# Routing of a mixture of experts: half 0's weight matching placed inside half 1's LayerNorm, and unread GpSimd products between half 1's first row transfers

### Which function is being tuned?

```python
x = x + 0.5 * ffn(layernorm(x))      # pass 0
x = x + mixer(layernorm(x))          # state-space layer, scanned over the sequence
x = x + 0.5 * ffn(layernorm(x))      # pass 1

def ffn(x):                          # x: 2048 tokens x 256
    probs = softmax(x @ Wr.T)        # 64 experts
    w, idx = top_k(probs, 8)
    w = w / sum(w)
    combine[t, idx] += w
    h = silu(x @ Wg[e]) * (x @ Wu[e])        # 96 wide, for each expert e
    out = einsum('eti,eih,te->th', h, Wd, combine)
```

### Which lines change?

Half 1's LayerNorm on VectorE takes the 24 matching steps of half 0 in between its parts (pass 0 only; three stay ahead). Transfers 1 to 11 of half 0 wait for matching steps, transfers 12, 13 and 14 for half 1's exponential, mask and ranks, and the other 49 follow. Ahead of each of the first 24 transfers of half 1, in both passes, GpSimd multiplies 128x320 elements into a place that nobody reads, and waits for it.

```diff
-        def layernorm_dve(e, r, streams, b=None):
+        def layernorm_dve(e, r, streams, b=None, beside=lambda first, last: None):
             runs = [(r + i, x) + LN_TILES[i] for i, x in enumerate(streams)]
+            beside(3, 9)
...
                 ins.then_inc(e_xc.sem, 1)
+            beside(9, 15)
...
                 e.reciprocal(rstd[:, :], std[:, :]).then_inc(e_rstd.sem, 1)
+            beside(15, 18)
...
-            layernorm_dve(e, r, half_streams(h))
+            def first_match(first, last):
+                for i in range(first, last):
+                    match_dve(e, 0, 0, i)
+
+            if g == 1:
+                layernorm_dve(e, r, half_streams(h), None, first_match)
+                first_match(18, 3 * TOPK)
+            else:
+                layernorm_dve(e, r, half_streams(h))
...
-            for i in range(3 * TOPK if h == 0 else 0):
+            for i in range((3 if g == 0 else 3 * TOPK) if h == 0 else 0):
                 match_dve(e, g, h, i)
...
+        e_un = ev("e_un")
+
+        def unread_pool(e, n):
+            e.tensor_tensor(xn1[:, 0, 0:5 * NE], constant("shift_mask")[:, 0:5 * NE], constant("shift_mask")[:, 0:5 * NE], ALU.mult).then_inc(e_un.sem, 1)
+            e.wait_ge(e_un.sem, e_un.at(n + 1))
+
+        def beside_router_pool(e, i):
+            if 1 <= i < 12:
+                e.wait_ge(e_mt.sem, e_mt.at(2 * i))
+            elif i == 12:
+                e.wait_ge(e_ex.sem, e_ex.at(2))
+            elif i == 13:
+                e.wait_ge(e_mask.sem, e_mask.at(2))
+            elif i == 14:
+                e.wait_ge(e_rank.sem, e_rank.at(2))
...
             for k in range(TOPK):
                 c = (h * RT + t) * TOPK + k
+                if g == 0:
+                    beside_router_pool(e, t * TOPK + k)
+                if h == 1 and t < 3:
+                    unread_pool(e, (g // NH2 * 3 + t) * TOPK + k)
                 e.indirect_dma_start(xd[0:NRB * P, :] if h == 0 else xd, bass.IndirectOffsetOnAxis(idx[:, c:c + 1], 0), xt[h][:, t, :], None).then_inc((a_sp[k % 2] if h == 0 else a_sc).sem, 16)
```

### What did one profiled run look like?

The page is one execution under the profiler, slowest core; times in us unless marked ns, Lnnn a source line. Parts: engine busy times, 40 slices in busy tenths (PEclk is TensorE's granted clock), DMA queues, the critical chain, the costliest instruction groups (busy, mean ns, idle before and its releaser), DMA issues.

```text
span 3495.3 us, 84316 instructions
## 1 busy us (share of the span) xinstructions
PE 2864.4 (82%) x28752; PEld 2173.5 (62%) x28752; DVE 2400.6 (69%) x3926; ACT 1817.4 (52%) x3740; POOL 1550.5 (44%) x1420
## 2 busy tenths in 40 slices
PE   4229997788888899999976999998899998549980
PEld 3128884566666666767754677676577676438870
DVE  5205354899999669888955988894788887323444
ACT  1006654666666266666514666672667664126550
POOL 2560151455555326555510555552356555240356
PEclk7559998889999899999978999998999998769995
DMA  9637894656666245565503656652566562548883
GB/s 389 230 119 248 266 299 133 183 174 184 179 182 182 76 144 161 157 174 159 138 3 114 168 162 172 176 150 68 163 176 168 168 176 81 206 141 255 274 271 108
DMA packets 315371, 609.75 MB, mean 174 GB/s; under 512 B 59152, under 2 KB 163728, under 8 KB 314128
## 3 DMA queue, kind: packets, MB, share of 16 engines
q1 hardware_dynamic: 290576, 539.83, 51.1%
q0 software_dynamic: 24576, 67.14, 5.8%
HBM read 446.25 MB, written 159.51 MB: 173 GB/s over the span
## 4 chain that ended last, share of the span: by engine, by line
PE 54%; DVE 19%; issue 9%; DMA 6%; another core or an unknown queue 6%; ACT 4%; SPq 1%; POOL 1%; DVEq 1%; ACTq 0%; POOLq 0%
PE bank L64 17%; PE bank L573 6%; PE bank L1330 4%; PE bank L1200 4%; DVE tmp L1278 3%; PE bank L1396 3%; DVE xbc L1254 3%; PE bank L1394 3%; PE bank L1370 2%; PE bank L1339 2%; PE bank L564 2%; PE cs_sn L587 2%; DMA rc_in<-decay_t 2%; PE bank L587 2%
## 5 line engine op out<-in xcount | busy, mean ns | idle before, releaser
L64 PE MATMUL bank<-xh,wb 128*128 128x512 f32 x2048 | 686.3, 417 | 71.6 <-ACT btr L1345 42.0
L64 PEld LDWEIGHTS bank<-xh,wb 128*128 128x128 f32 x2048 | 374.2, 193 | 189.2 <-ACT btr L1345 63.2
L1209 ACT ACTIVATE xbc<-bank,norm_w 128x512 f32<-128x512 f32 x512 | 350.7, 685 | 238.6 <-PE bank L64 231.9
L1298 POOL TENSOR_TENSOR sq<-cst,rho 128x512 f32<-128x512 f32 x128 | 133.5, 1043 | 741.5 <-DVE xbc L1254 416.8
L1286 POOL TENSOR_TENSOR rot<-rot,tmp 128x512 f32<-128x512 f32 x256 | 341.7, 1335 | 230.0 <-DVE tmp L1278 230.0
L64 PE MATMUL bank<-xl,wb 128*128 128x512 f32 x1024 | 409.4, 400 | 0.0
L573 PE MATMUL bank<-wgu,xgT 128*128 (+1 forms) x1536 | 328.3, 338 | 91.4 <-issue 59.8
L649 DVE TENSOR_TENSOR hh<-sg,bank 128x96 f32<-128x96 f32 x384 | 97.6, 254 | 416.9 <-ACT sg L623 240.1
L1287 POOL TENSOR_TENSOR rot<-rot,tmp 128x512 f32<-128x512 f32 x256 | 358.8, 1402 | 0.0
L1278 DVE SCALAR_TENSOR_TENSOR rot<-xbc,bias,cs_sn 128x1024 f32<-128x1024 f32 x256 | 325.5, 1271 | 8.4 <-DVE xbc L1254 6.8
L1278 DVE SCALAR_TENSOR_TENSOR tmp<-xbc,bias,cs_sn 128x1024 f32<-128x1024 f32 x256 | 326.3, 1275 | 0.0
(11 more groups left out here) (291 smaller groups left out, 6070.9 us busy)
## 6 DMA issues: line engine op xcount, KB each, us to landing
wb<-watt_dram SPq DMA_DIRECT2D x96, 1024.0 KB, 7.8
rr_bc<-rr_dram SPq DMA_DIRECT2D x128, 512.0 KB
yd<-ys SPq DMA_DIRECT2D x96, 512.0 KB
wd<-w_down SPq DMA_DIRECT2D x384, 96.0 KB
watt_dram<-wb SPq DMA_DIRECT2D x32, 1024.0 KB, 5.4
dt_bc<-row_dram SPq DMA_DIRECT2D x256, 128.0 KB
al_bc<-row_dram SPq DMA_DIRECT2D x256, 128.0 KB, 3.2
xd<-xg SPq DMA_DIRECT2D x12, 2048.0 KB, 24.0
```

The lines of the kernel that those rows point to most:

```text
L64: ins = e.matmul(dst, a, m, start=start and c == 0, stop=stop and c == n - 1, skip_group_check=not (start and stop))
L1209: e.activation(xbc[j % 4][:, i, :], of(i)[:, :], ACT.Copy, scale=norm_w[:, i:i + 1])
```

### How fast was the old version?

| | |
|---|---|
| time, median of 3 runs | 3493.24 us (3490.53 to 3499.15) |
| the profiled execution | 3497.1 us, span 3495.3 us |
| busy: PE, DVE, ACT, POOL | 2864.4, 2400.6, 1817.4, 1550.5 us |
| first transfer of half 0 issued (L494) | 55.34 us |
| last transfer of half 0 issued | 137.91 us |
| fill of `xd` with zeros on the DMA engines ends | 110.4 us |
| 16 paced gathers (L512) issued in pass 1 | from 3266.95 to 3297.21 us |

### What happened to the run time?

The edit saved 0.89% of the run time.

| | before | after |
|---|---|---|
| time, median | 3490.22 us (10 runs) | 3459.39 us (9 runs, 3451.24 to 3473.21) |
| ratio | | 0.9911, 95% interval 0.9895 to 0.9926 |
| span of the profiled execution | 3495.3 us | 3457.6 us |
| pass 0 ends (first matmul of the mixer's LayerNorm) | 547.31 us | 521.92 us |
| mixer, from there to pass 1's LayerNorm | 2442.1 us | 2446.8 us |

The change made the kernel 0.9% faster, which is small but clear of the spread. In the profiled executions 25.4 us came in pass 0 and 17.0 us in pass 1; 4.7 us went the other way in the mixer, whose code is the same. The mixer took 2434.0 to 2446.8 us in the eight profiled kernels of this study, so differences under some 10 us of the whole time are not read from one profile.

The account below looks back on a forecast made before the run. The prediction took starvation of the other engines beside unbroken indirect transfers as the bound. Routing 12 us plus products 2 x 8 us made 28 us less, forecast 3465 us, range 3440 to 3512 us.

Parts of the forecast that it names:

- That unbroken transfers starve the other engines, not their bytes: Beside unbroken indirect transfers every 1.25 us, DMA engines 29% busy, other engines get almost nothing done: one block in 10 us.
- The price and the yield of the products: Ahead of half 1's transfers: 24 products cost GpSimd 22 us a pass, gain 24 blocks or 37 us; 8 us counted.
- the best case: Gaps fully free the other engines in each pass: 24 blocks or 37 us, less 22 us, so 15 us a pass.
- The limit that I named: Only 32 blocks may go ahead; they are nearly done while the 24 spaced transfers go out in 52 us.
- The moved routing: In pass 0, half 1's LayerNorm and router run earlier; blocks and half 1's transfers start near 158 us, gaining about 12 us once.
- the sum of 28 us: Whole kernel: 12 us once from earlier routing plus 2 x 8 us from the products in two passes.
- The way to the other side: Transfers' own time starves, products only lengthen it: 2 x 22 us added, 12 saved, 3525 us; chance of slower 0.23.

### Why was the prediction right?

**The main cause.** The kernel became 0.9% faster (3490.22 to 3459.39 us) mainly because the products space out the first 24 indirect transfers of half 1, and the other engines can work between them. With unbroken transfers VectorE had done its product for 5 blocks when the last transfer of a pass was issued; with the products it was 26 and 30. With the products alone the kernel took 3471.09 us against 3489.78 us (ratio 0.9947, 0.9927 to 0.9967), 18.7 us of the 31; with the moved routing alone 3482.99 us (0.9988, 0.9974 to 1.0001), 6.8 us. The two add up to 25.5 us, near the whole within the spread of the runs. Each is worth more on top of the other: the routing adds 11.7 us to the products alone, the products 23.6 us to the routing alone. That the parts add up to less than the whole is within the spread; either way the products are the larger part.

**That unbroken transfers starve the other engines, not their bytes** was the basis of the forecast, read from DMA engines 29% busy while one block ran in 10 us. It held: with a quarter of the bytes the kernel took as long as before (0.9999) with the same 5 blocks through, though the DMA share fell from 0.39 to 0.18.

**The price and the yield of the products.** I forecast 22 us of GpSimd time a pass and 24 more blocks, 37 us, so 15 us at best, and counted 8. With the products alone the last transfer of pass 0 was issued 20.9 us later, 21 more blocks were through, and pass 0 ended 12.6 us sooner. In blocks the yield was near the best case: between spaced transfers a block takes 1.5 us, its full rate. In time the products alone gave 18.7 us by the medians, 9 us a pass and close to the 8 that I counted; the profile has 12.6 us in pass 0 and 14.5 us in pass 1, but its differences are uncertain by several us. The unbroken transfers had let 5 blocks through and not the 8 that I had read from the matmuls. The limit that I named, that only the first 32 blocks may go ahead, is what then stops them; in pass 0 it stands at block 28.

**The moved routing.** I forecast block 0 to start near 158 us and 12 us saved. The first load moved from 171.75 to 155.86 us, and half 1's indices were ready at 98.04 us, not starved, which I had left open. Without the products the 12 us were too much: the median fell by 6.8 us and pass 0 ended 9.4 us sooner, although the last transfer went out 16.3 us sooner, for the stall lasted 15.2 us behind it where it had lasted 9.7 us before. On top of the products the routing gave 11.7 us. So both terms of the sum of 28 us (12 and 2 x 8) have the right size, as far as the spread of the runs lets one say, and it came out near the measured 31. That the two would simply add up was assumed and not worked out.

**Held-back transfers and early LayerNorm.** When transfers 1 to 14 of half 0 were let go, the router stalled as before (indices at 157.63 us), but the transfers were out at 137.38 us and not at 148.56 us, and the kernel took 3455.07 us (0.9897, 0.9867 to 0.9928), no different from the change. That the LayerNorm stands earlier on VectorE therefore does most of the routing's part: in the profiled executions it took block 0's load from 171.63 us (products alone) to 162.00 us and the end of pass 0 from 534.7 to 525.6 us. The waits took the end on to 521.9 us, a step too small to be read from one profile.

**The way to the other side**, that the transfers' own time starves and products only lengthen it (3525 us), is refuted by 3471.09 us with the products alone.

**Is it the product or the gap?** The gap. With each product replaced by a wait for a block, the kernel took 3446.31 us (0.9873, 0.9840 to 0.9907); with products of 16 columns 3447.30 us (0.9879, 0.9856 to 0.9902) with 12 and 21 blocks through. Both medians lie some 12 us below that of the change, but each stands on four runs and its interval overlaps that of the change: that either is faster is suggested, not shown. Neither is the length of each gap all that counts. In pass 1, with nothing left over from half 0, the products of 16 columns let 17 blocks through in 26 us and the full ones 18; in pass 0 the small gaps needed until 184.22 us to bring the blocks to speed, where the change needed until 169.65 us.

**What stays open** is what the backlog consists of. While it lasts, a step that waits for another engine starts about 10 us late, and even transposes of TensorE that wait for nothing the profile shows come 2.8 us apart (139.74, 142.54 us in the kernel before). Signals or instructions held up would look like this, and no run tells them apart. Nor did a run change the number of rows in a transfer. The delay seems to belong to work that is done beside the transfers: in the change, where the others had run out of work during the last 40 of pass 0, the next load was issued 2.5 us behind the last transfer (254.90 and 252.39 us). The Trainium skill (Perfetto Trace Analysis, Per-engine timelines) says that a semaphore's propagation is not in the profile, which fits waits that the profile can put down to no releaser; no run here measures it. The Trainium skill's page "SBUF — State Buffer" (Who interferes with whom) says: "DMA never contends with a compute engine", and has only GpSimd's making of descriptors held up, by VectorE. Here the other engines are the ones held up beside such transfers, so these runs show a case that the sentence does not cover.

### What carries over to other kernels?

When GpSimd issues indirect transfers back to back and the other engines crawl with waits of unknown origin although the DMA engines are far from full, look at the period of the transfers before their bytes. Leave slack between them, or a pause ahead of them if others of their kind have just gone out, where other engines have work that may go ahead, and stop where that work runs out; letting a transfer wait for the consumer's progress costs no idle work and sizes the gap by itself. Count what may go ahead of the last transfer: beyond that I expect each spaced transfer to be pure delay, which no run here tried.

### What did the runs show of the hardware that I had not expected?

- 64 indirect transfers of 128 rows at 1.275 us each left the other engines 15 us behind: the last was issued at 232.03 us, and ScalarE's wait ended at 247.24 us with the DMA engines 7% busy.
- Rows of 256 bytes and of 1 KB starve the other engines alike, at the same 1.27 us a transfer.
- Slack first makes good what unbroken transfers left, and then lets the others run. Straight behind half 0's transfers the blocks came to speed at 169.65 us with the products, at 184.22 us with products of 16 columns and at once behind a pause of 10.3 us. An estimate from these times, at 1.275 us for each transfer issued until then: GpSimd had left 8 and 10 us of slack in the first two, about as much as in the pause. With the products but half 0's transfers not held back, GpSimd issued nothing from 138 to 158 us, and the blocks ran 1.0 us apart from the second on (timeline of VectorE, that kernel and then the change):

```profile
169.13 0.25 DVE L678 TENSOR_TENSOR hh<-sg,bank 128x96 f32<-128x96 f32 x1 [9.23 <-ACT sg L652]
169.91 0.25 DVE L678 TENSOR_TENSOR hh<-sg,bank 128x96 f32<-128x96 f32 x1 [0.52 <-issue]
```
```profile
160.40 0.25 DVE L680 TENSOR_TENSOR hh<-sg,bank 128x96 f32<-128x96 f32 x1 [60.20 <-issue]
169.65 0.25 DVE L680 TENSOR_TENSOR hh<-sg,bank 128x96 f32<-128x96 f32 x1 [9.00 <-issue]
```

- With nothing to make good, in pass 1, 17 blocks went through in 26 us beside transfers 1.54 us apart, and 18 beside transfers 2.05 us apart and more. At 1.275 us it was 5 in 80 us.
